# Fourteen warming matmuls in place of seven beside the last chunk's second norm, and two behind its turn

### Which function is being tuned?

```python
# x: (16, 512, 128); 16 heads of 32; layernorm without gain, eps 1e-5
x = x + layernorm(attn(layernorm(x)))      # second-order linear attention, decay 0.99
x = x + layernorm(ffn(layernorm(x)))

def attn(x):                               # q, k, v = x @ Wq, x @ Wk, x @ Wv per head
    def step(carry, qkv):
        C_prev = GAMMA * C
        G = GAMMA * G + outer(k_t, k_t @ C_prev)
        S = GAMMA * S + outer(k_t, k_t)
        C = C_prev + outer(q_t, v_t)
        o_t = q_t @ (S @ C - G)
    return out @ Wo

def ffn(x):                                # ternary weights, scaled; hidden width 512
    h = silu(tlin(x, w1)) * tlin(x, w2)
    h = gelu(tlin(h, h1)); h = gelu(tlin(h, h2))
    return tlin(h, w3)
```

### What was edited?

The row of warming matmuls in the slot of the last chunk's second norm grows from 7 to 14. Two more of the same are issued right behind the transpose of that chunk. Each multiplies a 128x128 bf16 tile of zeros with a 128x512 one, into a PSUM bank that is not in use at that point.

```diff
-WARM_START, WARM_XT, WARM_NORM = 16, 4, 7
+WARM_START, WARM_XT, WARM_NORM, WARM_TURN = 16, 4, 14, 2
...
                         m = nc.tensor.transpose(f_v[f][:, c, :], src[:, c, :], ident)
                     m.then_inc(t, 1)
+                    if (kind, u, n) == ("xt2", U - 1, 1):
+                        keep_warm(WARM_TURN)
                     if kind == "xt" and u == 0:
                         keep_warm(WARM_XT)
```

### What does the profiler show before the change?

How to read it: one execution, slowest core, us unless ns; L and a number is a source line. 1 busy time by engine, 2 the same in 40 slices (tenths; PEclk the granted TensorE clock), 3 DMA queues, 4 the chain that set the end, 5 groups by cost and what they waited for, 6 DMA issues and landing times.

```text
span 202.5 us, 8433 instructions; the slowest of 8 cores (198.5 to 202.5 us)
## 1 busy us (share of the span) xinstructions
PE 186.4 (92%) x3611; PEld 160.5 (79%) x3611; DVE 135.0 (67%) x417; ACT 104.3 (52%) x260; POOL 35.2 (17%) x71
## 2 busy tenths in 40 slices
PE   7869999999999998999999999999999999599960
PEld 2458898888898887789988788888899878399960
DVE  2655677787777988854685677655685888825552
ACT  3343567766755463675344446644236366349620
POOL 1022112332214320101130122111220102200011
PEclk9996999999999999999999999999999999969996
DMA  4961332162000000000000000000000000000011
GB/s 107 141 244 35 104 114 70 58 170 60 3 3 3 3 3 5 0 3 5 3 5 0 3 3 29 3 5 3 3 0 3 5 29 0 3 2 0 0 31 31
DMA packets 4839, 6.55 MB, mean 32 GB/s; under 512 B 576, under 2 KB 2752, under 8 KB 4800
## 3 DMA queue, kind: packets, MB, share of 16 engines
q1 hardware_dynamic: 4800, 5.98, 11.1%
HBM read 5.45 MB, written 0.52 MB: 30 GB/s over the span
## 4 chain that ended last, share of the span: by engine, by line
PE 74%; DVE 8%; ACT 5%; issue 5%; DMA 5%; SPq 1%; POOL 1%; POOLq 0%; DVEq 0%; ACTq 0%
PE ps L302 10%; PE ps L344 9%; PE ps L303 9%; PE ps L403 7%; PE ps L331 6%; PE ps L391 6%; PE ps L362 5%; PE ps L301 5%; DMA kkv<-w_qk 5%; PE ps L451 4%; PE ps L371 4%; PE ps L475 2%; PE ps L378 1%; PE ps L348 1%; PE ps L318 1%
## 5 line engine op out<-in xcount | busy, mean ns | idle before, releaser
L794 DVE TENSOR_TENSOR pm<-ps,table 128x512 f32<-128x512 f32 x32 | 22.1, 690 | 4.4 <-PE ps L403 3.7
L845 POOL TENSOR_TENSOR root<-ve,minus_half 128x2 f32<-128x2 f32 (+1 forms) x18 | 12.1, 670 | 68.8 <-DVE ve L691 45.0
L784 DVE TENSOR_TENSOR pds<-pds,table 128x128 f32<-128x128 f32 x32 | 9.5, 296 | 19.2 <-ACT pds L609 19.1
L801 DVE TENSOR_TENSOR wt<-ps,table 128x512 f32<-128x512 f32 x32 | 21.8, 681 | 0.0
L609 ACT ACTIVATE pds<-ps 128x320 f32<-128x320 f32 (+1 forms) x32 | 13.5, 421 | 16.1 <-PE ps L348 11.0
L344 PE MATMUL ps<-pm,kkv 128*32 128x128 f32 x512 | 21.1, 283 | 0.0
L866 POOL TENSOR_TENSOR kkv<-kkv,table 128x256 f32<-128x256 f32 x16 | 10.5, 654 | 51.6 <-ACT kkv L546 50.2
L546 ACT ACTIVATE kkv<-ps 128x512 f32<-128x512 f32 x16 | 9.5, 597 | 15.5 <-PE ps L303 15.5
L344 PEld LDWEIGHTS ps<-pm,kkv 128*32 128x32 f32 x512 | 12.3, 110 | 6.2 <-issue 5.8
L302 PE MATMUL ps<-gel_lo,wh_hi 128*128 128x256 f32 x64 | 15.9, 290 | 0.5 <-DVE xt_lo L724 0.5
L391 PE MATMUL ps<-qs,kt 32*128 32x128 f32 x256 | 16.1, 321 | 0.0
(11 more groups left out here) (124 smaller groups left out, 512.2 us busy)
## 6 DMA issues: line engine op xcount, KB each, us to landing
kkv<-w_qk SPq DMA_DIRECT2D x2, 256.0 KB, 6.5
kkv<-w_kv SPq DMA_DIRECT2D x2, 256.0 KB, 7.8
gel<-w SPq DMA_DIRECT2D x2, 256.0 KB, 9.3
pre<-h SPq DMA_DIRECT2D x2, 256.0 KB, 2.8
oe<-h SPq DMA_DIRECT2D x2, 256.0 KB, 3.1
x<-h SPq DMA_DIRECT2D x2, 256.0 KB, 2.6
out<-outt SPq DMA_DIRECT2D x4, 128.0 KB, 2.2
table<-tables SPq DMA_DIRECT2D x1, 384.0 KB, 10.0
```

Source lines behind the costliest of these rows:

```text
L794: tt(pm[:, n % 2], a_v, lower, ALU.mult).then_inc(s_m, 1)
L801: tt(wt[:, n % 2], w_v, lower, ALU.mult).then_inc(s_wt, 1)
L845: tt(root[:, i, cs], ve[:, i, cs], minus_half[:, cs], ALU.pow).then_inc(s_root[name], 1)
```

### How fast was the old version?

| | us |
|---|---|
| median of 3 runs | 203.49 |
| lowest, highest | 202.67, 204.13 |
| profiled execution, its own time | 204.41 |
| span of its slowest core (core 3) | 202.5 |
| spans of cores 0 to 7 | 199.1, 201.6, 199.1, 202.5, 198.5, 200.8, 198.5, 201.1 |
| mean granted clock of cores 0 to 7 | 0.992, 0.980, 0.983, 0.975, 0.991, 0.982, 0.990, 0.982 |
| PE busy on core 3 | 186.4 (92%) |

### Faster or slower?

New time over old: 0.9937, so faster.

| | before | after |
|---|---|---|
| median, us | 203.40 (13 executions) | 202.03 (13 executions) |
| ratio | | 0.9937, 95% interval 0.9909 to 0.9964 |
| profiled execution, us | 204.41 | 202.03 |
| span of its slowest core, us | 202.5 | 200.3 |
| cores whose clock fell behind the turn, in that execution | 5 of 8 | 0 of 8 |

The ratio, and the means of the spans, leave out executions in which cores of a die ran at a much lower clock (one of the 13 after the change, of 223.23 us). The change gains 0.6%, or 1.3 us, clear of the noise.

What follows compares the result with a forecast made beforehand. The prediction took TensorE, busy without a gap after its two waits for the norm, to set the pace up to the last products: 203.49 - 1.6 (clock fall) + 0.1 (added matmuls) = 202.0 us, range 201.0 to 203.6 us.

Steps and rivals of the forecast that it cites:

- the added matmuls cost nothing: Around the turn: seven more matmuls end before the norm releases it, two more fill the 0.48 us wait; cost 0 to 0.1 us.
- a fall costs 1.6 us: From the second wait's end to w3: 10.81 us on core 3 with the clock's fall, 9.20 us on core 0 without.
- the fall would go away: Behind the turn: idle time ahead of the products falls from 2.4 to about 0.5 us, and most cores keep their clock.
- The term of the sum that was a little too large: Stretch from the products behind the turn to w3: the gain, 1.6 us taken off 203.49 us.
- a side remark: Page's core table: mean clocks are lower on all the odd cores, and these end last; no size in time given.
- The strongest way to a slower kernel: Beside the norm: clock falls during warming, seven added take 3.0 us, products stay slow; 205.0 us, slower by over 1% 0.08.

### Why was the prediction right, and where a step of it was off?

The main cause, stated outright: ahead of the last chunk's feed-forward products TensorE waited for VectorE, 1.91 us before the transpose of the normalised chunk (the turn) and 0.48 us behind it. On five of eight cores of the traced execution this was followed by 3.4 us at a granted clock of 0.50. That cost 1.6 us in the stretch from the first of these products to the first of the w3 layer, in which TensorE is busy without a gap. Since the time is that of the slowest of eight cores, nearly every execution paid it: in 21 of 23 the slowest core was one whose mean granted clock was 0.985 or less, the mark that a fall leaves. Seven more warming matmuls of about 0.22 us each ((3.19 - 1.67)/7) fill all but 0.40 us of the wait before the transpose, and the fall does not come: 106 of 184 cores carried the mark before, 2 of 96 after. The mark doesn't tell this fall from one in the first 20 us; of the six falls in the trace of before, one was of that kind. The time went from 203.40 to 202.03 us, where 202.0 us was forecast.

- That the added matmuls cost nothing was forecast as 0 to 0.1 us, since they end before the norm releases the transpose. Measured: 0.40 us of wait is left, and the transpose and the products behind it are 0.78 us apart with and without them.
- That a fall costs 1.6 us was read from two cores. It held within one execution of the kernel with seven matmuls beside the norm and two behind the transpose: 10.81 us from the products to w3 on the core with a fall, 9.19 us on a core without.
- That the fall would go away was forecast for most cores. It went from all eight in the trace. With seven matmuls of 512 columns and nine of 16, the same number of instructions but 1.75 us idle, it came back (3 of 8 cores in the trace, ratio 1.001); with no warming matmuls there at all it came on all eight (ratio 1.0056).
- Which of the two parts does it, the seven beside the norm or the two behind the transpose, was left open. The seven alone give the whole gain (ratio 0.9922, 0.9894 to 0.9951), the two behind the transpose alone none that can be measured (0.9982, 0.9954 to 1.001). The two added nothing to the 0.6% that can be measured.
- The term of the sum that was a little too large is the gain. It took the 1.6 us of one core, less 0.1, for the gain of the slowest of eight. The ratio gives 1.3 us, and the mean of the slowest span went from 201.39 to 200.21 us, 1.2 us. The slowest core of before was in 21 of 23 executions one with a low mean clock; the slowest after is another core. In the traced execution it was core 3, which reached the transpose 1.3 us after core 7, for a reason that stays open. On core 3 the stretch itself gave back 1.28 us and not 1.6 us (10.81 to 9.53 us), as it has a longer form even at full clock, of which more below. That the median landed on the forecast to 0.03 us is partly luck: the three times shown before had a median of 203.49 us, 0.09 us above that of thirteen.
- The step that failed is a side remark, that the mean clocks are lower on all the odd cores and that these end last. That was one execution. Over 23, the low mean clock came 16, 16, 15, 10, 11, 15, 13 and 10 times on the cores 0 to 7: 51 times on odd cores and 55 times on even ones, and an odd core was the slowest in 13 of 23. Odd cores have no special part in it.
- The strongest way to a slower kernel, warming matmuls that themselves run at half clock, did not come up: on core 3 all fourteen took 3.19 us, where at half clock the seven added alone would take 3.0 us.

The granted clock in these rows is either 1.00, or 0.50, or a mixture in a stretch that contains the change between them, and behind the transpose it fell during the waits or up to 1.3 us after them, and rose again while TensorE was busy. The Trainium skill, page "TensorE: Matmul & The Clock Gate", section "What's actually happening", says that the throttled state is the default and that activity releases it, depending on how busy TensorE has been recently. The traces here agree, down to the two levels. The same section says that the monitor's period does not restart with the kernel, so that the moment of a change of clock differs from run to run. This fits that five of eight cores with the same waits fell and three did not, and that the half clock began at 176.4 us on core 1 and at 178.8 us on core 3. Why a given core is spared was not tested.

### What carries over to other kernels?

Where the metric is the slowest of many cores, a loss that hits each core by chance can be paid nearly every time, so making it rare is worth most of its full size (here 1.2 to 1.3 us of 1.6 us): look at the granted clock of every core in the stretch behind each wait, not only at the mean. Fill the wait with wide matmuls that end just before what TensorE waits for. Here it was busy time that counted, not the number of instructions, and a filler that ended inside the wait cost nothing: the transpose and the products stayed 0.78 us apart.

### What did the runs show of the hardware that was not expected?

Without a fall and at a granted clock of 1.00 the stretch from the first product behind the transpose to the first of w3 has two lengths. After the change cores 0, 2 and 6 took 9.17 to 9.19 us and cores 1, 3, 4, 5 and 7 took 9.53 us. The starts of the 80 products in it span 9.07 us on core 0 and 9.41 us on core 3, 114.8 and 119.1 ns from one to the next in the mean. With the seven added beside the norm alone one core of eight had the longer form, with the two behind the transpose alone one of the seven without a fall, and in the kernel before none of the three without a fall. It takes back about 0.3 us of the gain on such a core; what decides it stays open.

Behind the transpose the half clock lasted 3.4 us on 13 cores of the six traces, and 6.8 us on four cores of the kernel without warming matmuls there. No other length was seen.

The clock can also fall in the first 20 us, and the traces show what goes ahead of that. Between 8 and 20 us TensorE's single waits differ from core to core and from execution to execution. Of the 48 traced cores five had one of 1.5 us or more there, and four of these fell behind it: core 3 before the change (1.97 us), cores 3 and 6 with the two behind the transpose alone (1.79 and 1.50 us), and core 1 without warming matmuls (1.84 us). Core 7 before the change waited 1.77 us and did not fall, and no core with shorter waits fell. The change edits nothing that runs there. Core 3 before the change, 2 us each (stretch, its length, busy time of PE, PEld, DVE, ACT and POOL, granted clock, DMA share and GB/s; the wait ends at 14.61 us):

```profile
12.00:14.00 2.00, 0.64 (x10) 0.31 (x8) 0.47 (x1) 1.14 (x3) 0.00 (x0) 1.00 0.83 320
14.00:16.00 2.00, 1.39 (x7) 1.27 (x8) 1.97 (x6) 0.77 (x2) 1.26 (x2) 0.74 0.10 39
16.00:18.00 2.00, 2.00 (x18) 1.75 (x22) 1.11 (x5) 0.87 (x2) 0.00 (x0) 0.50 0.00 0
18.00:20.00 2.00, 2.00 (x37) 1.76 (x30) 0.75 (x3) 0.58 (x3) 0.61 (x1) 0.91 0.15 41
```

How many of the 106 marked cores of before had this early fall is not known, so a small part of the measured gain may be the luck of the first 20 us. It can hardly be a large one: the two kernels with fourteen matmuls start in the same way, and only 4 of their 144 cores carry the mark of a fall anywhere.
